# First two groups' query, key, value and output products in whole fp32, parts of these weights made later, and a new order of work

### What does this kernel compute?

```python
nx = _ln(x, ln1_g, ln1_b)
q = (nx @ wq + bq).reshape(b, s, H, HD).transpose(0, 2, 1, 3)
k = (nx @ wk + bk).reshape(b, s, H, HD).transpose(0, 2, 1, 3)
v = (nx @ wv + bv).reshape(b, s, H, HD).transpose(0, 2, 1, 3)
...
scores = jnp.einsum('bhqd,bhkd->bhqk', q, k) / np.sqrt(HD) + bias
attn = jax.nn.softmax(scores, axis=-1)
out = jnp.einsum('bhqk,bhkd->bhqd', attn, v)
out = out.transpose(0, 2, 1, 3).reshape(b, s, d)
x1 = residual + (out @ wo + bo)
n2 = _ln(x1, ln2_g, ln2_b)
mlp = jax.nn.gelu(n2 @ w1 + b1, approximate=False) @ w2 + b2
return x1 + mlp
```

### Which lines change?

For groups 0 and 1 (`WHOLE`) the query, key, value and output products are plain fp32 matmuls of the weights as landed and the unsplit activations, so they wait for the landing and for ScalarE's copy alone. The two chunks land in a tile of their own (`first_raw`), and their high and low parts, which groups 2 and 3 use, are made later. `nx_split` and `att_lo` are gone for groups 0 and 1. The identity products stay, in other places. The lists of TensorE, VectorE, ScalarE and GpSimd have a new order throughout; that of the transfers is as before. The diff, with the lists cut to their beginnings:

```diff
@@ -21,6 +21,8 @@
 
 WARM = [12, 4, 4, 4]
 
+WHOLE = [0, 1]
+
 FAST = [3]
 
 UPPER = [1, 2]
@@ -51,7 +53,7 @@
 SPLITS = [QK, VO, FUSE, FUSE + 1, UP, UP + 1, DOWN, DOWN + 1, ATT, ATT + 1, LABEL, LABEL + 1, GATE, GATE + 1, GATE + 2]
 
 HI_POOL, LO_POOL = [UP, UP + 1, DOWN, DOWN + 1, ATT, ATT + 1, LABEL, LABEL + 1, GATE, GATE + 1, GATE + 2], [LABEL, LABEL + 1, GATE, GATE + 1, GATE + 2]
-HI_ACT, LO_DVE = [c for c in SPLITS if c not in HI_POOL], [c for c in SPLITS if c not in LO_POOL]
+HI_ACT, LO_DVE = ([*range(FUSE, UP), QK, VO] + [c for c in SPLITS if c >= UP and c not in to] for to in (HI_POOL, LO_POOL))
 
 SLOT = dict(zip(SPLITS, (0, 1, 2, 2, 3, 4, 5, 6, 7, 8, 0, 1, 3, 4, 5)))
 FUSED, SLOTS = 2, 9
@@ -67,70 +69,69 @@
...
     "act":
-        "edges:0 split_hi:0 nxT:0 q:0 split_hi:1 k:0 edges:1 nxT:1 exps0:0 split_hi:2 q:1 split_hi:3 exps1:0 k:1 "
-        "probT_act0:0 probT_act1:0 nxT:2 exps0:1 att:0 q:2 k:2 exps1:1 probT_act0:1 n2T:0 exps0:2 probT_act1:1 gelu0:0 "
-        "att:1 nxT:3 gelu1:0 gelu2:0 exps1:2 gelu3:0 probT_act0:2 q:3 k:3 n2T:1 gelu0:1 probT_act1:2 gelu1:1 att:2 "
...
+        "edges:0 nxT:0 q:0 k:0 edges:1 nxT:1 exps0:0 q:1 k:1 split_hi:2 split_hi:3 nxT:2 exps1:0 probT_act0:0 "
+        "split_hi:0 split_hi:1 probT_act1:0 exps0:1 att:0 exps1:1 q:2 k:2 probT_act0:1 probT_act1:1 exps0:2 att:1 "
+        "n2T:0 nxT:3 exps1:2 gelu0:0 probT_act0:2 q:3 gelu1:0 gelu2:0 k:3 gelu3:0 probT_act1:2 n2T:1 gelu0:1 gelu1:1 "
...
     "dve":
-        "stats1:0 apply1:0 split_lo:0 nx_split:0 edge_bias:0 stats1:1 split_lo:1 apply1:1 peaks0:0 nx_split:1 stats1:2 "
-        "v:0 peaks1:0 apply1:2 split_lo:2 shares0:0 stats1:3 v:1 edge_bias:1 split_lo:3 shares1:0 probT_dve0:0 "
-        "peaks0:1 probT_dve1:0 nx_split:2 split_lo:4 split_lo:5 shares0:1 att_lo:0 peaks1:1 x1:0 probT_dve0:1 apply2:0 "
-        "shares1:1 peaks0:2 n2_split:0 probT_dve1:1 apply1:3 peaks1:2 split_lo:6 att_lo:1 split_lo:7 nx_split:3 "
...
+        "stats1:0 apply1:0 edge_bias:0 stats1:1 apply1:1 peaks0:0 v:0 stats1:2 apply1:2 peaks1:0 stats1:3 shares0:0 "
+        "edge_bias:1 split_lo:2 split_lo:3 nx_split:2 probT_dve0:0 v:1 shares1:0 peaks0:1 split_lo:0 probT_dve1:0 "
+        "peaks1:1 split_lo:1 apply1:3 shares0:1 split_lo:4 x1:0 shares1:1 probT_dve0:1 peaks0:2 apply2:0 probT_dve1:1 "
+        "peaks1:2 split_lo:5 n2_split:0 nx_split:3 shares0:2 x1:1 split_lo:6 v:2 hid_split0:0 split_lo:7 split_lo:8 "
...
     "pe":
-        "warm:0 warm:1 nx_turned:0 warm:2 warm:3 q:0 k:0 scores:0 nx_turned:1 v:0 q:1 fuse:0 fuse:1 v:1 k:1 "
-        "probs_turned0:0 scores:1 probs_turned1:0 nx_turned:2 attend:0 q:2 k:2 wo:0 scores:2 probs_turned0:1 "
-        "n2_turned:0 v:2 probs_turned1:1 up0:0 attend:1 nx_turned:3 up1:0 wo:1 up2:0 q:3 up3:0 down0:0 probs_turned0:2 "
-        "k:3 v:3 n2_turned:1 down1:0 scores:3 probs_turned1:2 up0:1 down2:0 up1:1 attend:2 down3:0 up2:1 turned_0:0 "
...
+        "warm:0 warm:2 nx_turned:0 warm:1 q:0 k:0 warm:3 scores:0 nx_turned:1 v:0 q:1 k:1 fuse:0 fuse:1 nx_turned:2 "
+        "v:1 probs_turned0:0 scores:1 probs_turned1:0 q:2 attend:0 wo:0 k:2 probs_turned0:1 scores:2 probs_turned1:1 "
+        "v:2 n2_turned:0 attend:1 nx_turned:3 wo:1 up0:0 v:3 q:3 probs_turned0:2 up1:0 k:3 up2:0 down0:0 up3:0 "
+        "probs_turned1:2 scores:3 n2_turned:1 down1:0 attend:2 up0:1 down2:0 up1:1 down3:0 up2:1 turned_0:0 wo:2 "
...
@@ -303,12 +304,15 @@
             nx_of = two_of("nx", [P, PAIR, D])
             prob = sb("prob", [P, PAIR, HEADS, P], F32, encoder)
             probT = sb("probT", [P, PAIR, HEADS, P], F32, encoder)
-            attT = pair("attT", [P, C, TOK], encoder)
+            attT_hi, (attT_full, attT_lo) = sb("attT_hi", [P, C, TOK], F32R, encoder), in_place("attT_lo", [P, C, TOK], encoder)
+            attT = attT_hi, attT_lo
             n2 = sb("n2", [P, PAIR, D], F32, encoder)
             n2T_hi, (n2T_full, n2T_lo) = sb("n2T_hi", [P, C, TOK], F32R, encoder), in_place("n2T_lo", [P, C, TOK], encoder)
             n2T_parts = n2T_hi, n2T_lo
             hid_hi = [sb(f"hid_hi{i}", [P, 2, TOK], F32R, encoder) for i in range(HID)]
             hid_full, hid_lo = zip(*(in_place(f"hid_lo{i}", [P, 2, TOK], encoder) for i in range(HID)))
+
+            first_raw = sb("first_raw", [P, 2, CH], F32, encoder)
             edge_bias_b = sb("edge_bias", [P, groups, PAIR, P], F32, encoder)
 
 
@@ -384,6 +388,13 @@
             i = (4 * g.group + p) % HID
             return hid_full[i], (hid_hi[i], hid_lo[i])
 
+        def parts_made(g):
+
+            return len([i for i in range(g.now) if i not in WHOLE])
+
+        def landed_raw(chunk):
+            return first_raw[:, chunk, :] if chunk < FUSE else w_raw[:, SLOT[chunk], :]
+
         def two(g, b):
             return 2 * g.group + b + 1
 
@@ -428,7 +439,7 @@
 
             def load_w(c):
                 chunk = c.group
-                landing = fuse_raw[:, chunk - FUSE, :] if FUSE <= chunk < UP else w_raw[:, SLOT[chunk], :]
+                landing = fuse_raw[:, chunk - FUSE, :] if FUSE <= chunk < UP else landed_raw(chunk)
 
                 if chunk == LABEL:
                     sp.wait_ge(ev["qk_psum"], 2 * groups)
@@ -588,7 +599,7 @@
                     act.activation(w[0][:, FUSED, which * 512:(which + 1) * 512], bank[4 + which][:, :], ACT.Copy).then_inc(landed["w_hi"], 1)
                     return
                 act.wait_ge(w_landed[LANDING[chunk]], 16 * LANDED[chunk])
-                act.activation(w[0][:, SLOT[chunk], :], w_raw[:, SLOT[chunk], :], ACT.Copy).then_inc(landed["w_hi"], 1)
+                act.activation(w[0][:, SLOT[chunk], :], landed_raw(chunk), ACT.Copy).then_inc(landed["w_hi"], 1)
 
             def scaled_columns(dst, psum, done, scale, bias):
                 for m in range(C):
@@ -645,7 +656,7 @@
             def att(g):
                 act.wait_ge(ev["att_psum"], g.now)
                 wait(act, ev["wo_psum"], g.before)
-                act.activation(attT[0][:, :, :], halves(bank[4][:, :]), ACT.Copy).then_inc(ev["att_hi"], 1)
+                act.activation((attT_full if g.group in WHOLE else attT_hi)[:, :, :], halves(bank[4][:, :]), ACT.Copy).then_inc(ev["att_hi"], 1)
 
             def gelu(p):
                 def piece(g):
@@ -806,7 +817,7 @@
                     dve.tensor_tensor(lo, bank[4 + which][:, :], hi, ALU.subtract).then_inc(landed["w_lo"], 1)
                     return
                 hi, lo = (t[:, SLOT[chunk], :] for t in w)
-                dve.tensor_tensor(lo, w_raw[:, SLOT[chunk], :], hi, ALU.subtract).then_inc(landed["w_lo"], 1)
+                dve.tensor_tensor(lo, landed_raw(chunk), hi, ALU.subtract).then_inc(landed["w_lo"], 1)
 
             def nx_split(g):
                 dve.wait_ge(ev["nxT_full"], g.now)
@@ -1104,6 +1115,33 @@
                     last = pe.matmul(out, s_hi, m_hi, start=False, stop=stop and i == len(stationary) - 1, skip_group_check=True)
                 return last
 
+            def operands(g, name, chunk):
+
+                if g.group in WHOLE:
+                    pe.wait_ge(w_landed[chunk], 16)
+                    pe.wait_ge(ev["nxT_full"] if name == "nxT_lo" else ev["att_hi"], g.now)
+                else:
+                    weights(chunk)
+                    pe.wait_ge(ev[name], parts_made(g))
+
+            def raw(chunk, which, c, first=0, n=D):
+                at = (which * C + c) * D + first
+                return first_raw[:, chunk, at:at + n]
+
+            def feature_products(g, out, chunk, which):
+                if g.group not in WHOLE:
+                    return feature_rows(out, lambda c, m: part(chunk, (which * C + c) * D + m * P), nxT_of(g)[1])
+                for m in range(C):
+                    last = product(out[:, m * TOK:(m + 1) * TOK], [raw(chunk, which, c, m * P, P) for c in range(C)], [nxT_of(g)[0][:, c, :] for c in range(C)])
+                return last
+
+            def token_products(g, out, chunk, which, full, parts):
+                if g.group not in WHOLE:
+                    return token_rows(out, lambda c: w_vo(which, c), parts)
+                for b in range(PAIR):
+                    last = product(out[:, b * D:(b + 1) * D], [full[:, c, b * P:(b + 1) * P] for c in range(C)], [raw(chunk, which, c) for c in range(C)])
+                return last
+
             def feature_rows(out, weight, actT):
 
                 for m in range(C):
@@ -1135,24 +1173,21 @@
                 transposes(front(g)[0], nx_of[g.group % 2]).then_inc(ev["nxT_psum"], 1)
 
             def q(g):
-                weights(QK)
-                pe.wait_ge(ev["nxT_lo"], g.now)
+                operands(g, "nxT_lo", QK)
                 if g.group in UPPER[1:]:
                     pe.wait_ge(ev["v_done"], g.before)
-                feature_rows(front(g)[1], lambda c, m: w_qk(0, c, m * P, P), nxT_of(g)[1]).then_inc(ev["qk_psum"], 1)
+                feature_products(g, front(g)[1], QK, 0).then_inc(ev["qk_psum"], 1)
 
             def k(g):
```

(14 more changed lines are left out.)

### What does the profiler show before the change?

How to read it: one execution, slowest core, us unless ns; L and a number is a source line. 1 busy time by engine, 2 the same in 40 slices (tenths; PEclk the granted TensorE clock), 3 DMA queues, 4 the chain that set the end, 5 groups by cost and what they waited for, 6 DMA issues and landing times.

```text
span 268.6 us, 5386 instructions; the slowest of 8 cores (264.5 to 268.6 us)
## 1 busy us (share of the span) xinstructions
PE 242.4 (90%) x1992; PEld 227.6 (85%) x1992; DVE 195.5 (73%) x574; ACT 155.1 (58%) x410; POOL 134.3 (50%) x168
## 2 busy tenths in 40 slices
PE   7588788789999999999999999998999999999950
PEld 7587678669899989988999998986999998899940
DVE  2459769898699857775749767899773659786644
ACT  1367757888749695829765456744452546433440
POOL 2131655464771522252199099997739612005754
PEclk9979979999999999999999999999999999999995
DMA  5789920000500000200000140000000000000112
GB/s 134 228 238 281 270 91 0 2 0 14 146 5 0 2 0 2 79 2 0 0 2 1 58 179 1 2 0 0 2 0 2 0 2 1 0 4 0 39 41 78
DMA packets 6874, 12.82 MB, mean 48 GB/s; under 512 B 576, under 2 KB 4672, under 8 KB 6720
## 3 DMA queue, kind: packets, MB, share of 16 engines
q1 hardware_dynamic: 6848, 12.48, 15.6%
HBM read 11.43 MB, written 1.05 MB: 46 GB/s over the span
## 4 chain that ended last, share of the span: by engine, by line
PE 57%; DVE 18%; ACT 10%; POOL 7%; issue 4%; DMA 2%; SPq 0%; POOLq 0%; ACTq 0%; DVEq 0%
PE bank L1102 13%; PE bank L1104 12%; PE bank L1103 12%; PE bank L1096 11%; PE bank L1091 3%; DVE prob L885 2%; ACT prob L634 2%; DMA adj_in<-in_adj 2%; PE bank L1185 2%; PE bank L1168 2%; DVE hid_lo L795 2%; DVE w_lo L809 1%; ACT X L703 1%; POOL rstd L480 1%; ACT hid_lo_full L656 1%
## 5 line engine op out<-in xcount | busy, mean ns | idle before, releaser
L504 POOL TENSOR_TENSOR prob<-prob,share_e 128x1024 f32<-128x1024 f32 x8 | 15.2, 1898 | 29.6 <-DVE share_e L896 29.6
L477 POOL TENSOR_SCALAR neg<-mv 128x2 f32<-128x2 f32 x15 | 4.2, 280 | 49.8 <-DVE mv L783 49.6
L1102 PE MATMUL bank<-xT_hi,w_lo 128*128 128x256 f32 x80 | 24.3, 304 | 4.8 <-DVE xT_lo L795 4.8
L634 ACT ACTIVATE prob<-prob,shift_e 128x128 f32<-128x128 f32 x64 | 24.8, 391 | 2.2 <-DVE shift_e L889 2.2
L703 ACT ACTIVATE X<-X,offset,rstd 128x256 f32<-128x256 f32 x30 | 16.4, 594 | 15.3 <-POOL offset L484 15.3
L1103 PE MATMUL bank<-xT_lo,w_hi 128*128 128x256 f32 x80 | 23.3, 291 | 0.0
L1104 PE MATMUL bank<-xT_hi,w_hi 128*128 128x256 f32 x80 | 23.2, 290 | 0.0
L779 DVE BATCH_NORM_STATS2 stats<-X 128x6 f32<-128x256 f32 x46 | 17.2, 417 | 4.7 <-DMA cols<-in_cols 3.5
L656 ACT ACTIVATE hid_lo_full<-bank,cols 128x256 f32<-128x256 f32 x32 | 13.4, 471 | 12.5 <-PE bank L1104 12.4
L1102 PEld LDWEIGHTS bank<-xT_hi,w_lo 128*128 128x128 f32 x80 | 15.8, 198 | 5.6 <-issue 2.9
L1102 PE MATMUL bank<-n2T_hi,w_lo 128*128 128x256 f32 x64 | 18.9, 295 | 0.7 <-DVE n2T_lo L795 0.3
(11 more groups left out here) (168 smaller groups left out, 931.6 us busy)
## 6 DMA issues: line engine op xcount, KB each, us to landing
w_lo_full<-in_w SPq DMA_DIRECT2D x13, 512.0 KB, 5.5
w_hi_full<-in_w SPq DMA_DIRECT2D x2, 512.0 KB, 6.0
rows<-in_rows SPq DMA_DIRECT2D x1, 1024.0 KB, 8.0
out_rows<-X SPq DMA_DIRECT2D x4, 256.0 KB, 2.2
X<-in_x SPq DMA_DIRECT2D x2, 256.0 KB, 4.0
X<-in_x SPq DMA_DIRECT2D x1, 512.0 KB, 5.4
adj_in<-in_adjT SPq DMA_DIRECT2D x1, 512.0 KB, 3.9
rows<-in_rows SPq DMA_DIRECT2D x1, 384.0 KB, 5.4
```

Of the source, the lines that this page charges most:

```text
L504: pool.tensor_tensor(p_, p_, share.unsqueeze(2).broadcast_to([P, HEADS, P]), ALU.mult).then_inc(ev["prob"], 1)
L634: last = act.activation(p_, p_, ACT.Exp, bias=shift[:, h:h + 1], scale=att_scale, accum_out=total[:, h:h + 1])
L1102: pe.matmul(out, s_lo, m_hi, start=start and i == 0, stop=False, skip_group_check=True)
```

### How long did it take before?

| what | value |
|---|---|
| time, median of 3 runs (269.0 to 269.83) | 269.26 us |
| the profiled execution's own time | 270.57 us |
| its span on the slowest core | 268.6 us |
| spans of the 8 cores | 264.5 to 268.6 us |
| PE, DVE, ACT, POOL busy | 242.4, 195.5, 155.1, 134.3 us |

### What was expected?

VectorE was taken as the fuller engine before 60 us, TensorE as the bound after. From 269.3 us, less 3.7 at the start, plus 2.2 extra TensorE work, less about 1.0 for VectorE: 266.8 us, range 264.4 to 269.4 us.

### Did it help?

The kernel now needs 2.6% less time.

The changed kernel takes 262.2 us (261.86 and 262.53) against 269.2 us before, a ratio of 0.974 (95% interval 0.970 to 0.977): 7.0 us faster, where 2.5 us were forecast and 264.4 us was the lower end of the range. Of 29 executions of kernels with whole products 21, two of the changed kernel's four among them, had some cores at a mean granted clock of 0.81 to 0.88 and took 277.5 to 294.1 us, which none of 18 with split products and new lists did; times and spans here are of executions or cores without that.

What follows compares the result with a forecast made beforehand.

Steps and rivals of the forecast that it cites:

- the new order changes the end little: End of the kernel: the new order of the engines' lists was expected to change little there, with no time in the sum.
- TensorE being nearly always busy from 60 us on: From 60 us on: time saved earlier is kept only as far as TensorE's total of work and pauses shrinks.
- the first product would begin at 9.8 instead of 12.63 us: Start: without the weight and activation splits ahead, the first product follows right behind the identity products, near 9.8 us.
- The price of 0.45 us for a whole product: First queries and keys: an fp32 product is two records, 0.45 us together, against 3 x 0.12 for a split one.
- the 3.7 us: Start: the first group's eight queries and keys end at 13.4 instead of 17.1 us, 3.7 us gained.
- 2.2 (TensorE's extra work): First two groups: the other 24 products add 24 x 0.09 = 2.2 us on TensorE, some of it in its pauses.
- 1.0 (VectorE's relief): Before 60 us: VectorE, there full, loses four subtractions and two copies, 3.6 us; about 1.0 us was counted as gain.
- The strongest way to the other side: Halved clock in fp32 products and postponed splits delaying the third group's queries use up the gain: 270.8 us; slower had 0.13.

### Why the prediction had the direction right and the size wrong

The forecast was 266.8 us, 2.5 us faster than before; measured were 262.2 us, 7.0 us faster.

**The main cause.** Some 5 of the 7.0 us come from the new order behind 112 us, far behind the products that the change names. With whole products and the new order up to 112 us alone the kernel took 267.27 us, and 262.2 us with the new order to the end; the median core's span goes 265.8, 263.7, 259.0 us. In the stretch from 112 to 250 us TensorE of core 0 issues 1001 matmuls in the kernel before and 1000 with the old order put back there, but 1035 with the change. What fell away are small waits of TensorE. The chief ones of the kernel before in that stretch, core 0 (us in total, times, longest):

```profile
PE bank L1091 <- ACT X L703: 0.9, 3, 0.4
PE bank L1102 <- DVE hT_lo L795: 0.8, 1, 0.8
PE bank L1102 <- DVE hid_lo L795: 0.5, 1, 0.5
PE bank L1102 <- DVE Y_lo L991: 0.4, 1, 0.4
```

These four make 2.6 us. In a list of the waits over 0.15 us the changed kernel shows none in that stretch, in any core; with the old order put back behind 112 us there are 3.4 us of them again, and split products with the new lists from 62 us on have none either. The gaps too short for that list matter as well: priced by their usual distance to the next, the matmuls begun between 112 and 250 us are worth about 4 us more than before in core 0, and about 3 us more in the median core. The new lists bring the third group's layers forward: its queries of the second layer start at 152 instead of 168 us and those of the third at 177 instead of 193 us (the median of the cores), so that its matmuls stand ahead of and between the label products of the first two groups, whose parts VectorE and ScalarE still have to make. That this is what fills the waits is read from the lists and was not tried apart.

**The step that failed** was "the new order changes the end little", a term that the sum put at nothing; the runs put it at some 5 us. It rested on TensorE being nearly always busy from 60 us on, 9 in all slices but one until the last two. But a 9 means 90% or more, and busy time includes matmuls that follow each other late: 190 us at 9 had room for 5 us. The one 8, at 181 to 188 us, where a 9 stands after, was a sign. The numbers to read were the waits of that stretch and the matmuls per window, not the digit.

**The start.** That the first product would begin at 9.8 instead of 12.63 us, and queries and keys end at 13.4 instead of 17.1 us, was nearly right: 10.19 and 13.8 us. The price of 0.45 us for a whole product was 0.46 us when taken the same way (3.69 us for eight), though the two records of one start only 0.216 us apart, and the clock stayed at the full level (granted 1.00 from 10 to 13 us) where the wait had been. But the loss to half clock that the first products had before was a matter of the core: three of the eight cores of the kernel before had none, and their spans, 264.5 to 265.3 us, are the shortest.

**What became of the 3.7 us.** They were to be gained at the first products, and 3.3 us are there when these end. The next limit takes some: the second group's rows land at 14.3 us, VectorE waits 4.76 us for them, and the transposes of that group start 2.4 us earlier than before (the median of the cores). Forecast for the front were 3.7 - 2.2 (TensorE's extra work) + 1.0 (VectorE's relief) = 2.5 us, and TensorE's lead at 60 us (how much less work it has left than in the kernel before, each matmul priced by its usual distance to the next) is 2.5 us, with 2.1 us measured at the end when only the front has the new order. That the total agrees is in part luck. The start's gain was not carried through: the lead is none at 40 us and is won between 40 and 60 us. In 8 to 60 us TensorE stands for 11.3 us before, 9.2 with whole products in the old lists, and 6.8 with the change (the median of the cores), so some 2.4 of the 4.5 us of standing that went belong to the new lists, for which the forecast had no term. The extra work of all whole products is some 2.7 us, where it had 2.9. The 1.0 us for VectorE had no working, and no run shows it by itself.

**Products and order need each other in the front.** With whole products and the old lists the kernel was 0.8% slower (median core 265.7 us, as before): TensorE stood 2.1 us less before 60 us and worked some 2.7 us longer. With split products and the new lists from 32 us on it was 0.9% slower: TensorE waited 2.7 us for the attention output's low part, which whole products do without. That fits the forecast's reason, that whole products take work off a full VectorE, but it paid only in an order made for it.

**The strongest way to the other side** had the clock halved during the longer products and the later parts of the weights holding up the third group, at 270.8 us. That figure doesn't follow from its own terms: 269.3 us with the gain used up and 3 us of extra work is 272.3 us. At the start the clock stayed full; five of the eight cores have a stretch of 3.4 to 6.8 us at half clock between 30 and 39 us instead, and the third group's keys start 1 us later than before. Both lie inside the 2.5 us.

**What stays open.** The two halves don't add freely. The new order behind 112 us was worth 5 us behind the new front and 1.2 us behind the old one, where 2.2 us were lost at the cut itself to pauses and half clock. With split products and the new lists from 62 us on the kernel was 2.6 us faster, and TensorE's lead rose from -1.9 us at 110 us to 2.3 us at 240 us, nearly as much as with the change (2.4 to 6.7 us). So the gain at the end doesn't need the whole products, only lists that fit each other where it begins, and whether lists made for split products in the front could keep all of it was not tried. With whole products, the new lists to 62 us and the old ones behind, one execution took 270.28 us: the front's 2.2 us were gone by 70 us. The two kernels with the new front and the old lists behind, cut at 62 and at 112 us, and the one with two additions of GpSimd moved rest on a single time each, with the spans of further cores for the one cut at 112 us.

### What carries over to other kernels?

A change that comes with new lists for every engine is two changes: price the order by the waits and the instructions per window of each later stretch, and never by a busy digit of 9. Taking work off one engine in a tightly interleaved kernel is worth little until the lists are made again for the new times, and lists made for it can be worth less than the old ones without it. Try the parts apart by cutting the lists at a time, and look at the seam first: the cut itself cost some 2 us in three of the kernels here and nothing in a fourth.

### What did the runs show of the hardware?

VectorE and GpSimd slowed each other on fp32 tensors in SBUF. With two 128x512 additions of GpSimd beside them, three subtractions of VectorE took 5.1 instead of 3.04 us, the additions 3.19 us for two where one alone took 1.28 us, and the whole kernel 1.7 us more. In another kernel GpSimd's copy of a 128x1024 weight chunk took 2.03 us beside a subtraction of VectorE that took 2.05 us, where each alone takes 1.1 and 1.2 us. The Trainium skill, page "SBUF — State Buffer", section "SBUF: two separate sides", says that a VectorE instruction with two SBUF inputs and a GpSimd instruction that reads SBUF lock a shared pair of ports in turn, the later one blocked until the other has ended. The trace agrees: a 0.69 us subtraction that started 0.38 us into the first addition took 1.66 us.

Pauses of TensorE and half clock (1.2 GHz, granted 0.50) went together, but not in every core: in the kernel before five of eight cores had a stretch of 3.4 or 6.8 us at half clock that began at 11 to 14 us, around the pause of 2.76 us, and cores with the same lists and a similar pause had none.
